# Ten resident weight buffers moved by 96 bytes within the partition

## What was changed

Two unused buffers are allocated around the weights, of 24 and 8 fp32 elements in each partition (96 and 32 bytes), and a filler buffer behind the main stage's buffers becomes 32 elements (128 bytes) shorter. The ten weight buffers so begin 96 bytes further on in each partition; the buffers behind them begin 128 bytes further on, up to the filler, and those behind the filler where they began before. Every buffer other than the weights keeps its address modulo 128.

```diff
+        sb("before_weights", [128, 24])
         wqh, wql = sb("wqh", [128, 2, 1024], F32R), sb("wql", [128, 2, 1024], F32R)
         w1h, w1l = sb("w1h", [128, 2, 1024], F32R), sb("w1l", [128, 2, 1024], F32R)
         w2h, w2l = sb("w2h", [128, 8, D], F32R), sb("w2l", [128, 8, D], F32R)
         wgh, wgl = sb("wgh", [128, 2, 1408], F32R), sb("wgl", [128, 2, 1408], F32R)
         wdh, wdl = sb("wdh", [128, 6, D], F32R), sb("wdl", [128, 5, D], F32R)
+        sb("after_weights", [128, 8])
...
         Mh, Ml = sb("Mh", [128, 8, D], F32R), sb("Ml", [128, 8, D], F32R)
         Xb = [Xb0, sb("xb1", [128, 4, D])]
-        sb("main_rest", [128, 714])
+        sb("main_rest", [128, 682])
```

## The computation

```python
def attn(src):
    q, k, v = heads(src @ Wq + bq), heads(src @ Wk + bk), heads(src @ Wv + bv)
    Q, K = elu(q) + 1, elu(k) + 1
    KV = einsum("bshd,bshm->bhdm", K, v)
    Z = 1 / (einsum("bshd,bhd->bsh", Q, K.sum(axis=1)) + 1e-6)
    o = einsum("bshd,bhdm,bsh->bshm", Q, KV, Z).reshape(b, s, 1024)
    x = layer_norm(src + o @ Wo + bo, g1, be1)
    return layer_norm(x + gelu(x @ W1 + b1) @ W2 + b2, g2, be2)

def ffn(x):                      # fp4_linear rounds x and w by blocks of 16
    return fp4_linear(silu(fp4_linear(x, w_gate)) * fp4_linear(x, w_up), w_down)

xn = layernorm(x)
return x + attn(xn) * silu(ffn(xn))
```

## Where the time went without the edit

| | before |
|---|---|
| median of 3 runs | 1687.46 us (1687.39 to 1687.77) |
| span of the profiled execution | 1686.4 us |
| PE (TensorE matmul) busy | 1656.8 us, 98% |
| PEld (weight load) busy | 1479.6 us, 88% |
| DVE (VectorE) busy | 1322.5 us, 78% |
| ACT (ScalarE) busy | 967.4 us, 57% |
| POOL (GpSimd) busy | 777.8 us, 46% |
| granted TensorE clock | 9 tenths or more in each of 40 slices |

### One profiled run, no edit

How to read it: one execution, slowest core, us unless ns; L and a number is a source line. 1 busy time by engine, 2 the same in 40 slices (tenths; PEclk the granted TensorE clock), 3 DMA queues, 4 the chain that set the end, 5 groups by cost and what they waited for, 6 DMA issues and landing times.

```text
span 1686.4 us, 30547 instructions
## 1 busy us (share of the span) xinstructions
PE 1656.8 (98%) x11105; PEld 1479.6 (88%) x11105; DVE 1322.5 (78%) x2587; ACT 967.4 (57%) x1754; POOL 777.8 (46%) x718
## 2 busy tenths in 40 slices
PE   8999999999999999999999999999999999999997
PEld 6878888888889899999999998989999999999897
DVE  6685664555879797978889797979797888879796
ACT  6565666655464646465555546464646555555644
POOL 4564444434234544444353534444444436353446
PEclk9999999999999999999999999999999999999999
DMA  7322323322200101021010102010100201010100
GB/s 233 118 85 83 101 75 116 120 91 91 92 1 1 51 1 51 26 79 51 1 51 2 51 2 104 1 51 2 51 26 27 77 29 51 1 51 2 51 2 25
DMA packets 69986, 89.36 MB, mean 53 GB/s; under 512 B 8383, under 2 KB 54603, under 8 KB 68814
## 3 DMA queue, kind: packets, MB, share of 16 engines
q1 hardware_dynamic: 69838, 87.42, 15.6%
HBM read 53.30 MB, written 34.10 MB: 52 GB/s over the span
## 4 chain that ended last, share of the span: by engine, by line
PE 60%; DVE 9%; issue 2%; POOL 1%; ACT 1%; DVEq 0%
PE QH L81 7%; PE QH L82 7%; PE QH L83 7%; PE AC L83 7%; PE AC L81 7%; PE AC L82 7%; PE GU L81 4%; PE GU L83 4%; PE GU L82 4%; PE TT L814 2%; DVE hb L1758 1%; DVE bslna L1838 1%; DVE hb L1756 1%; PE QH L712 1%; DVE AC L1829 1%
## 5 line engine op out<-in xcount | busy, mean ns | idle before, releaser
L1210 ACT ACTIVATE rh<-QH 128x512 fp32r<-128x512 f32 x256 | 147.3, 596 | 83.5 <-DVE QH L1916 79.5
L81 PE MATMUL GU<-wgh,xqh 128*128 128x352 f32 x512 | 171.0, 334 | 8.0 <-DVE hb L1758 7.4
L2414 POOL TENSOR_TENSOR hb<-hb,rs_h 128x704 f32<-128x704 f32 x64 | 89.1, 1392 | 171.6 <-DVE rs_h L1765 171.6
L82 PE MATMUL GU<-wgl,xqh 128*128 128x352 f32 x512 | 165.7, 324 | 0.0
L83 PE MATMUL GU<-wgh,xql 128*128 128x352 f32 x512 | 165.5, 323 | 0.0
L1931 DVE TENSOR_TENSOR rl<-QH,rh 128x512 fp32r<-128x512 f32 x128 | 85.6, 688 | 99.2 <-ACT rh L1210 78.3
L81 PE MATMUL AC<-w2h,rh 128*128 128x256 f32 x512 | 145.9, 285 | 0.0
L81 PE MATMUL AC<-Mh,rh 128*128 128x256 f32 x512 | 145.0, 283 | 0.0
L83 PE MATMUL AC<-w2h,rl 128*128 128x256 f32 x512 | 144.3, 282 | 0.0
L82 PE MATMUL AC<-w2l,rh 128*128 128x256 f32 x512 | 143.8, 281 | 0.0
L82 PE MATMUL AC<-Ml,rh 128*128 128x256 f32 x512 | 142.2, 278 | 0.0
(11 more groups left out here) (241 smaller groups left out, 5713.9 us busy)
## 6 DMA issues: line engine op xcount, KB each, us to landing
xa<-in_L_attn_src SPq DMA_DIRECT2D x16, 512.0 KB, 4.3
xt_scratch<-xth SPq DMA_DIRECT2D x32, 256.0 KB, 2.7
xt_scratch<-xtl SPq DMA_DIRECT2D x32, 256.0 KB, 3.0
xb<-in_L_attn_src SPq DMA_DIRECT2D x16, 512.0 KB, 4.2
xnTh<-xt_scratch SPq DMA_DIRECT2D x32, 256.0 KB, 4.7
xnTl<-xt_scratch SPq DMA_DIRECT2D x32, 256.0 KB, 5.5
out<-x SPq DMA_DIRECT2D x15, 512.0 KB, 6.8
m_scratch<-mh SPq DMA_DIRECT2D x16, 256.0 KB, 2.4
```

Source lines behind the costliest of these rows:

```text
L81: e.matmul(outp, lh, rh, start=start, stop=False, skip_group_check=check)
L82: e.matmul(outp, lh, rl, start=False, stop=False, skip_group_check=check)
L1210: e.activation(RH[j % 4][:], src, ACT.Copy).then_inc(S[sem], 1)
L2414: e.tensor_tensor(hb, hb, spread(rs_h[i % 2][:], 44), ALU.mult).then_inc(S["hin"], 1)
```

## On the chip

Change in run time: -0.44%.

With the weights moved the kernel takes 1680.37 us (median of 5 runs, 1679.09 to 1682.02) against 1687.46 us: a ratio of 0.9956, 95% interval 0.9946 to 0.9967. The profiled execution's span went from 1686.4 to 1678.5 us.

A forecast was written before the change was run, and what follows sets the result against it. The prediction took TensorE, its matmuls busy 98% of the span, to bound the kernel. From 1687 us, two thirds of the middle of a 12 to 29 us gain, some 13 us, gave 1674 us, between 1653 and 1692.

The forecast's parts named there:

- TensorE's matmul steps bound the main stage: Main stage: matmuls busy 98% of the span, following without a gap, so the step from start to start counts.
- M, streamed through the same loop at another address: Comparison in w2's loop: M steps 113 ns, w2 120 ns; moved weights may behave like M.
- The rival by which M's step was short only because of its neighbours: Streamed matmuls: only what runs beside M differs, nothing moves, 1687 us; chance 0.25 for the same time.
- waits on VectorE would hold part back: VectorE, 78% busy, ends some waits; two thirds of the middle of the gain remains, some 13 us.
- the same 3 to 7 ns: Matmuls streaming w2, gate and up, and down weights: each of 4,160 gains 3 to 7 ns.
- a faster or slower load of wq and w1 would vanish under the longer matmul: Stationary loads of wq and w1: a changed load time can hide under a longer matmul; no gain counted.
- only the starts of the weights move: Whole kernel: only where operands begin in the ten weight buffers moves; no instruction added, removed or reordered.
- 12 to 29: Sum over 4,160 matmuls streaming weights, before waits: 12 to 29 us gained.

## Review

### Why the kernel became faster, and which steps of the forecast held

**The cause.** In these runs TensorE's step from one matmul to the next becomes about 2 to 5 ns shorter or longer when the streamed operand, or the stationary operand loaded beside it, begins elsewhere in the partition. The 96 bytes shortened the step from one w2 matmul to the next from 119.7 to 115.2 ns, of wd from 119.8 to 115.0 and of w1 from 234.0 to 229.0. Moving only w2, wg and wd took the kernel from 1687.75 to 1680.13 us in the runs of that comparison; moving only wq and w1 took it to 1684.96, by the ratio of means a gain of some 2 us. So the streamed weights carry most of the gain. No work was added or removed, the mean granted clock was 0.996 before and after, and w2's step fell whichever engines ran beside it (from 119.9 to 113.7 ns with VectorE alone, from 119.7 to 114.7 with three engines busy).

**What held.** The forecast said that TensorE's matmul steps bound the main stage, that M, streamed through the same loop at another address, shows what the moved weights would do, and that 1674 us was likeliest, between 1653 and 1692. Direction and range held, though the gain was 7 us where 13 were likeliest. M stood 224 bytes past a multiple of 256, exactly where the change puts w2 and wd, and they took over its step: 115.2 and 115.0 ns against M's 114.7. The rival by which M's step was short only because of its neighbours falls with that. That waits on VectorE would hold part back also held: crossing from w2's matmuls to w1's took 3.7 us more, as a wait for VectorE's read of the QH bank grew in 15 of the 47 crossings (to 0.2 us each, 3.0 us in all).

**What was mis-sized: the gate and up weights.** The forecast gave all 4,160 streaming matmuls the same 3 to 7 ns. w2 and wd got 4.5 and 4.8, at the middle of that, 6.4 and 4.8 us in sum. The 1,536 over wg got 1.8 ns on their plain steps, and 0.9 us in sum, as 60 instead of 50 of their steps were long ones; the forecast had 5 to 11 us. With w2, wg and wd moved alone, wg got 2.5 us in sum. The comparison came from 256-column matmuls of one kind and was carried over to 352 columns, whose stationary operand moved as well.

**What was wrong: the stationary side hides.** The forecast said that a faster or slower load of wq and w1 would vanish under the longer matmul. With those two alone moved, w1's step fell to 229.9 ns though its streamed operand stayed in place. In the whole change w1's steps save 3.3 us. wq's step did not gain in that run (234.1 ns against 233.1), so the stationary start alone does not decide it either. The pair of starts fits, but wq and w1 also stand at different places of the loop.

**What was left out: M itself.** The forecast said that only the starts of the weights move. The buffers behind them, M among them, moved by 128 bytes and keep their address only modulo 128, and M's step grew from 114.7 to 117.1 ns, 3.4 us in sum. With those buffers moved alone and the weights in place, M was at 117.0 ns; with them moved by 256 instead, at 114.8. So for M 128 bytes matter and 256 do not.

**The sum.** w2, wd, w1 and wg save 15.4 us. M's 3.4 and the crossing from w2 to w1 (3.7) give back 7.1. That leaves 8.3, near the 8.1 us between the first and the last matmul, the 7.9 of the span and the 7.1 of the medians. The forecast was for 13, with some 7 held back by waits. That 7.1 were given back is luck: half of it is M's loss, for which the forecast had no term, and w1's 3.3 us, also missing from it, make up for that half. w2, wd and wg, the only savings it had, came to 12.1 us, the low end of its 12 to 29.

**Ports and gaps.** The Trainium skill (SBUF - State Buffer, section "Who interferes with whom") gives TensorE two independent read ports, one for the streamed operand and one for weight loads, and names the port pair that VectorE and GpSimd share as the only place of contention. The trace before agrees for w2, whose step was 119.3 to 119.9 ns with VectorE alone, with VectorE and ScalarE, and with all three busy. But the two sides of a matmul are not independent in time: moving wq and w1 alone, with w1's streamed operand in place, took w1's step from 234.0 to 229.9 ns. For the gap between back-to-back matmuls of 256 columns, with no time for weight loads, the Trainium skill (TensorE: Matmul & The Clock Gate, section "Back-to-back issue gap") has 262 cycles, an estimate of 109 ns at 2.4 GHz. In these traces such steps, each with its own weight load, averaged 114.5 to 120 ns, and 2 to 5 ns of that depended on the addresses.

**What stays open.** Which pairs of addresses are fast is not known. Of w2's starts tried against the same stationary start, 128 modulo 256 bytes gave 119.7 ns, 160 gave 118.7, 192 gave 118.2 and 224 gave 115.2 to 116.1; M at 96 gave 117.1. For wq, moving the streamed operand from 64 to 192 with the stationary one at 128 brought 233.1 down to 230.1 ns. Each kernel was profiled once, and kernels with the same starts differ by about 1 ns (wd at 224: 115.0, 115.8 and 116.6), so smaller differences say little. M always moved together with the other buffers of the main stage, so its own start is not separated from theirs. Why a start matters at all, such as by a collision of weight loads with the stream inside SBUF, no run shows.

### What to carry to other kernels

Where TensorE runs without gaps, read the step from one start to the next for each streamed buffer, and compare buffers that go through the same loop: a difference of 4% between two of equal shape, as here, is a reason to try other starts. Padding ahead of a buffer is a cheap trial, but it moves everything behind it, so look for operands that lose too; here one lost 3.4 us, although its address modulo 128 was kept. Gains on PE's steps then pass through the waits, so expect to lose a part of them; here 3.7 us went at one crossing.

### What the hardware showed that was not expected

M's steps stand at two levels within one execution, with the same starts: nine of them took 1.02 us (113.3 ns) at 1224.58 us in the kernel whose other buffers moved by 256 bytes, and later in that trace five times three steps took 1.77 us (118.0 ns):

```profile
1228.33 0.28 PE L83 MATMUL AC<-Mh,rl 128*128 128x256 f32 x1
...
1230.10 0.28 PE L83 MATMUL AC<-Mh,rl 128*128 128x256 f32 x1
```

The starts shift how often each level occurs. Taken three steps in a row, without waits, none of 1,227 triples over w2 averaged below 114 ns before the change, and 734 did after it; for M the count went from 870 to 175 of about 1,264. What picks the level at a given moment is open.
